# Bfloat16 spreading of the coefficient rows, three state-space arrays left in PSUM, and new orders

**Profiler page.** The page is one execution under the profiler, slowest core; times in us unless marked ns, Lnnn a source line. Parts: engine busy times, 40 slices in busy tenths (PEclk is TensorE's granted clock), DMA queues, the critical chain, the costliest instruction groups (busy, mean ns, idle before and its releaser), DMA issues.

```text
span 739.2 us, 25719 instructions
## 1 busy us (share of the span) xinstructions
PE 649.1 (88%) x11131; PEld 375.6 (51%) x11131; DVE 569.2 (77%) x1078; ACT 519.2 (70%) x964; POOL 361.2 (49%) x317
## 2 busy tenths in 40 slices
PE   2667778989998899999989999898999999999983
PEld 2234445555546466545655465554565645555431
DVE  3879789988796799987698779885989986465451
ACT  1244358787868697778858787777887768878762
POOL 7444667757262727485355354472656563221010
PEclk9989899999999999999999999999999999999996
DMA  4332122122102111202112112221110100000001
GB/s 94 67 69 49 38 65 51 45 46 57 44 10 52 28 44 31 62 22 50 44 26 66 29 43 57 61 48 39 34 29 16 25 17 13 19 2 13 13 12 27
DMA packets 77596, 28.72 MB, mean 39 GB/s; under 512 B 69281, under 2 KB 77473, under 8 KB 77473
## 3 DMA queue, kind: packets, MB, share of 16 engines
q1 hardware_dynamic: 71300, 25.92, 15.4%
q10 hardware_dynamic: 6173, 1.05, 0.8%
HBM read 13.25 MB, written 3.05 MB: 22 GB/s over the span
## 4 chain that ended last, share of the span: by engine, by line
PE 46%; DVE 20%; ACT 14%; DMA 6%; issue 5%; SPq 4%; POOL 2%; ACTq 2%; POOLq 0%; DVEq 0%
PE ring L1244 9%; PE ring L1258 7%; PE ring L1346 5%; PE ring L1359 4%; ACT pm L1048 4%; DVE carry_A L1683 3%; PE ring L1425 2%; SPq L726 2%; PE ring L1231 2%; PE ring L1434 2%; PE ring L1211 2%; DVE hidw L1796 2%; DMA x_C<-x_C 1%; DMA x_B<-x_B 1%; PE ring L1454 1%
## 5 line engine op out<-in xcount | busy, mean ns | idle before, releaser
L1048 ACT ACTIVATE pm<-ring,two_col 93x744 f32<-93x744 f32 x128 | 106.6, 874 | 19.1 <-PE ring L1346 18.4
L908 POOL TENSOR_TENSOR q_exp<-qk,mask_q 128x1488 f32<-128x1488 f32 x16 | 44.3, 2771 | 37.1 <-DVE qk L1741 37.0
L1346 PE MATMUL ring<-q_exp,qk 32*93 32x372 f32 x512 | 56.1, 509 | 4.4 <-ACT yT L1055 0.7
L1796 DVE TENSOR_TENSOR hidw<-hid,ring 128x744 f32<-128x744 f32 x48 | 44.3, 923 | 15.7 <-PE ring L1415 8.1
L886 POOL TENSOR_TENSOR du_A<-delta_A,x_A 128x744 f32<-128x744 f32 x16 | 30.0, 1875 | 53.9 <-ACT delta_A L986 39.2
L1083 ACT ACTIVATE hid<-ring,b_col 128x372 f32<-128x372 f32 x96 | 49.3, 568 | 8.3 <-PE ring L1434 4.5
L1359 PE MATMUL ring<-pm,v 97*32 97x93 f32 x2048 | 53.1, 245 | 0.5 <-ACT pm L1048 0.4
L1090 ACT ACTIVATE hid<-ring,b_col 128x744 f32<-128x744 f32 x48 | 42.3, 881 | 15.1 <-PE ring L1425 10.8
L1359 PEld LDWEIGHTS ring<-pm,v 97*32 97x32 f32 x2048 | 42.1, 110 | 14.2 <-issue 4.9
L893 POOL TENSOR_TENSOR base_A<-base_A,carry_A 128x744 f32<-128x744 f32 x16 | 33.2, 2076 | 32.0 <-DVE carry_A L1695 27.9
L919 POOL CAST gate_part<-gate 93x144 bf16<-93x144 f32 x16 | 5.4, 336 | 83.4 <-DVE gate L1791 83.4
(11 more groups left out here) (349 smaller groups left out, 1839.7 us busy)
## 6 DMA issues: line engine op xcount, KB each, us to landing
xin_A<-in_x_dram SPq DMA_DIRECT2D x62, 93.0 KB
xin_B<-in_x_dram SPq DMA_DIRECT2D x62, 93.0 KB
x_A<-x_A SPq DMA_DIRECT2D x32, 93.0 KB, 2.3
x_B<-x_B SPq DMA_DIRECT2D x32, 93.0 KB, 2.9
x_C<-x_C SPq DMA_DIRECT2D x32, 93.0 KB, 2.2
out_dram<-osb SPq DMA_DIRECT2D x15, 186.0 KB
x_D<-x_D SPq DMA_DIRECT2D x32, 46.5 KB, 2.0
w<-in_L_ffn_expert_w_dram SPq DMA_DIRECT2D x6, 48.0 KB
```

Source lines behind the costliest of these rows:

```text
L1048: a.activation(pm[q % 2][h][0:TOUT].rearrange("m a j n -> m a (j n)"), out_of(f"att.s{q}{h}", g)[0:TOUT, :, 0:COLS], ACT.Square, bias=two_ ...
L1346: ins = mm(o[h][0:TOUT, b, 0:COLS], qk[r:r + 32, 1, q * TOUT:(q + 1) * TOUT], q_exp[r:r + 32, q].rearrange("p j n -> p (j n)"), start=True ...
L1796: tt(hidw[k][:], hid2[:], out_of(f"ffn.g_{k}", g)[:, :, 0:COLS], ALU.mult).then_inc(me, 1)
```

**Old kernel.**

| what | value |
|---|---|
| time, median of 3 runs | 741.2 us (737.34 to 743.2) |
| profiled execution, span | 739.2 us |
| TensorE matmul (PE) | 649.1 us busy, 88% |
| TensorE weight load (PEld), overlaps PE | 375.6 us, 51% |
| VectorE (DVE) | 569.2 us, 77% |
| ScalarE (ACT) | 519.2 us, 70% |
| GpSimd (POOL) | 361.2 us, 49% |
| chain that ended last | PE 46%, DVE 20%, ACT 14%, DMA 6% |

**Reference program.**

```python
def _ssm_layer(x, A_log, Dp, W_dbc, W_dt, b_dt):
    A = -jnp.exp(A_log)
    dbc = jnp.einsum('ble,ce->blc', x, W_dbc)
    delta, Bm, Cm = jnp.split(dbc, [DT_RANK, DT_RANK + N_STATE], axis=-1)
    delta = jax.nn.softplus(jnp.einsum('blr,er->ble', delta, W_dt) + b_dt)
    dA = jnp.exp(delta[..., None] * A)
    dBx = (delta * x)[..., None] * Bm[:, :, None, :]
    ...                                   # h_t = dA_t * h_(t-1) + dBx_t
    y = jnp.einsum('blen,bln->ble', hs, Cm)
    return y + Dp * x
# router
expert_logits = jax.nn.softmax(rh @ router_w2 + router_b2, axis=-1)
top_w, top_i = jax.lax.top_k(expert_logits, TOP_K)
routing_weights = jax.nn.softmax(top_w, axis=-1)
```

**Modification.**

1. The ones matrices `row_back` become bfloat16. POOL splits each unit's coefficient rows into three bfloat16 parts in four small operations ("three"); the reduction makes three copies of each row, a mask keeps one part in each copy, and one bfloat16 matmul over all of them adds the parts up again. The order is now row copy (ScalarE), three (POOL), dpre, b, c (TensorE).
2. b·du is written back into the PSUM bank of b and the scan reads it there; s·du is written back into the bank of s and read there by the next operation. The operands of the scan are multiplied first and added second. The vin tiles share the quad tiles, and those two banks are held until the scan and until "based". 
3. The router's small arrays stay in the bank of ffn.lg until the gate is made.
4. The orders of all five engines and the bank numbers are new. `row_back` is built on VectorE and not on POOL.

```diff
-        row_back = {j: sb(f"row_back_{j}", [P, 2, P]) for j in ("dpre", "b", "c")}
+        row_back = {j: sb(f"row_back_{j}", [P, 2, P], BF16) for j in ("dpre", "b", "c")}
...
         JOBS = {f"{u}.{j}": (2, f"dve {u}.{r}") for u in UNITS
-                for j, r in (("z", "quad"), ("b", "vin"), ("s", "base"), ("c", "carry"))}
+                for j, r in (("z", "quad"), ("b", "scan"), ("s", "based"), ("c", "carry"))}
...
-                 "ffn.rh": (2, "act ffn.rh"), "ffn.lg": (1, "dve ffn.route1"), "ffn.gT": (1, "act ffn.gateT"),
+                 "ffn.rh": (2, "act ffn.rh"), "ffn.lg": (1, "dve ffn.gate"), "ffn.gT": (1, "act ffn.gateT"),
...
+                if s == "three":
+                    need(g_, f"act {u}.row")
+                    need(0, "dve prep.back")
+                    need(g_, f"pe {u}.dpre", f"pe {u}.b", f"pe {u}.c", back=1)
+                    r, hi, left, three = (t_[u][:] for t_ in (rows, rows_hi, rows_left, rows_three))
+                    g.tensor_scalar(hi, r, row_mask[:, 0:1], None, ALU.mult).then_inc(me, 1)
+                    need(g_, f"pool {u}.hi")
+                    g.tensor_tensor(left, r, hi, ALU.subtract).then_inc(me, 1)
+                    need(g_, f"pool {u}.left")
+                    g.tensor_scalar(hi, left, row_mask[:, 1:2], None, ALU.mult).then_inc(me, 1)
+                    need(g_, f"pool {u}.mid")
+                    g.tensor_tensor(three, left, hi, ALU.subtract).then_inc(me, 1)
...
                 elif s in ("dpre", "b", "c"):
-                    need(g, f"act {u}.row")
-                    if g == 0:
-                        pe.wait_ge(sem("spots"), 9)
+                    need(g, f"pool {u}.three")
                     o = bank(g, f"{u}.{s}")
                     chunk = wide // 2
                     for h in range(2):
                         for b in range(2):
                             for to in (0, E):
-                                r = E * b
-                                ins = mm(o[to:to + E, b, h * chunk:(h + 1) * chunk], row_back[s][r:r + E, h, to:to + E],
-                                         rows[u][r:r + E, :], start=True, stop=True, tile_position=(r, to))
+                                r, at = E * b, h * chunk + (512 - wide if s == "b" and b == 0 else 0)
+                                ins = mm(o[to:to + E, b, at:at + chunk], row_back[s][r:r + E, h, to:to + E],
+                                         rows_three[u][r:r + E, :], start=True, stop=True, tile_position=(r, to))
...
                 if s == "vin":
-                    o = made_by("b")
+                    need(g, f"pe {u}.b")
                     need(g, f"pool {u}.du")
-                    tt(halves(vin[u][:, 1:W + 1]), o, halves(du[u][:]), ALU.mult).then_inc(me, 1)
+                    tt(b_made(u, g), b_made(u, g), du[u][:], ALU.mult).then_inc(me, 1)
                 if s == "scan":
...
-                    v.tensor_tensor_scan(carry[u][:], vin[u][:, 0:W], dec[u][:], 0.0, ALU.add, ALU.mult).then_inc(me, 1)
+                    v.tensor_tensor_scan(carry[u][:], dec[u][:], b_made(u, g), 0.0, ALU.mult, ALU.add).then_inc(me, 1)
                 if s == "base":
                     o = made_by("s")
...
-                    tt(halves(base[u][:]), o, halves(du[u][:]), ALU.mult).then_inc(me, 1)
+                    tt(o, o, halves(du[u][:]), ALU.mult).then_inc(me, 1)
                 if s == "based":
...
-                    stt(halves(base[u][:]), xs[u][:, 0::2, :], d_col[:, l:l + 1], halves(base[u][:]), ALU.mult, ALU.add).then_inc(me, 1)
+                    stt(halves(base[u][:]), xs[u][:, 0::2, :], d_col[:, l:l + 1], out_of(f"{u}.s", g)[:, :, 0:wide],
+                        ALU.mult, ALU.add).then_inc(me, 1)
```

More of the change, by code:

```diff
@@ L95, in audio_tower @@
         tick_pool = sb("tick_pool", [1, 2])
-        tick = sb("tick", [1, 13])
+        tick = sb("tick", [1, 14])
         clamp_col = sb("clamp_col", [P, 1])
@@ L106, in audio_tower @@
         row_in = sb("row_in", [P, 16])
-        row_back = {j: sb(f"row_back_{j}", [P, 2, P]) for j in ("dpre", "b", "c")}
+        row_back = {j: sb(f"row_back_{j}", [P, 2, P], BF16) for j in ("dpre", "b", "c")}
+        row_of = sb("row_of", [P, 8, 3])
+        row_more = sb("row_more", [P, 8, 3])
+        row_last = sb("row_last", [P, 8])
+        row_mask = sb("row_mask", [P, 2])
         cols = sb("cols", [P, 4 * LAYERS])
@@ L152, in audio_tower @@
         soft = per_unit("soft")
-        quad = per_unit("quad")
+        quad = per_unit("quad", 1)
         delta = per_unit("delta")
@@ L156, in audio_tower @@
         dec = per_unit("dec")
-        vin = per_unit("vin", 1)
         carry = per_unit("carry")
         base = per_unit("base")
+        vin = quad
         seen = sb("seen", [P, 4, NG])
         rows = {u: sb(f"rows_{u}", [P, WIDE[u] // 2]) for u in UNITS}
+        rows_hi, rows_three = ({u: sb(f"rows_{n}_{u}", [P, WIDE[u] // 2], BF16) for u in UNITS}
+                                         for n in ("hi", "three"))
+        rows_left = {u: sb(f"rows_left_{u}", [P, WIDE[u] // 2]) for u in UNITS}
         gen_w = sb("gen_w", [P, 2, P])
@@ L184, in audio_tower @@
         rh = sb("rh", [P, COLS])
[L185 to L188, removed]
+        oh0 = sb("oh0", [TOUT, GB, NX])
         st = sb("st", [TOUT, 8, GB])
@@ L589, in audio_tower @@
                  "pool ffn.split": ["hi", "mid", "rest", "lo"]}
-        SSM_STEPS = ["sp swap", "pe row", "act row", "dve most", "pe dpre", "act exp", "act ln", "dve delta", "pool du", "act decay",
+        PARTS |= {f"pool {u}.three": ["hi", "left", "mid", "three"] for u in UNITS}
+        SSM_STEPS = ["sp swap", "pe row", "act row", "dve most", "pool three", "pe dpre", "act exp", "act ln", "dve delta", "pool du", "act decay",
                      "pe z", "dve quad", "pe b", "dve vin", "dve scan", "pe s", "dve base", "dve based",
@@ L704, in qk_made, with b_made, router @@
             return out_of("att.qk", g)[:, :, i * COLS // 2:(i + 1) * COLS // 2]
+        def b_made(u, g):
+            return out_of(f"{u}.b", g).rearrange("p b c -> p (b c)")[:, 512 - WIDE[u]:512 + WIDE[u]]
+        def router(g, k):
+            n_at = 64 * ("lg", "pr", "key", "rsum").index(k)
+            o_ = out_of("ffn.lg", g)[0:TOUT, 0]
+            return o_[:, n_at:n_at + GB] if k == "rsum" else o_[:, n_at:n_at + GB * NX].rearrange("m (b e) -> m b e", e=NX)
         def columns(ap, u):
@@ L731, in _ @@
             load(w_bc[:, :, 0, :], W_dbc[:, 1:1 + 2 * NS, :].rearrange("l r e -> r l e"), "first")
-            load(w_c0, W_dbc[:, 1 + NS:1 + 2 * NS, :].rearrange("l r e -> r l e"), "first")
+            load(w_c0[1:NS], W_dbc[:, 2 + NS:1 + 2 * NS, :].rearrange("l r e -> r l e"), "first")
             for i, src in enumerate((W_dbc[:, 0, :], W_dt.rearrange("l e r -> (l r) e"))):
@@ L801, in _ @@
                             pattern=[[-1, P]], channel_multiplier=1).then_inc(sem("ident"), 1)
-            spots = sem("spots")
-            for t_ in row_back.values():
-                g.memset(t_[:], 0.0).then_inc(spots, 1)
-            pool.wait_ge(spots, 3)
-            for i in range(2):
-                for k, t_ in enumerate(row_back.values()):
-                    v_ = t_[:].rearrange("r h (o c) -> r h o c", o=2)
-                    g.affine_select(out=v_, in_=v_, compare_op=ALU.not_equal, fill=1.0, base=-(E * i + 16 * i + k),
-                                    pattern=[[-32, 2], [16 * (2 * i - 1), 2], [0, E]], channel_multiplier=1).then_inc(spots, 1)
-                pool.wait_ge(spots, 6 + 3 * i)
             pool.wait_ge(sem("ident"), 2)
@@ L967, in ssm @@
                     need(g, f"pe {u}.row")
-                    need(g, f"pe {u}.dpre", f"pe {u}.b", f"pe {u}.c", f"dve {u}.most", back=1)
+                    need(g, f"pool {u}.three", f"dve {u}.most", back=1)
                     a.activation(rows[u][:], out_of(f"{u}.row", g)[:, 0, 0:WIDE[u] // 2], ACT.Copy).then_inc(me, 1)
@@ L1071, in experts @@
                     need(g, "dve ffn.shift")
-                    need(g, "dve ffn.diff", back=1)
-                    a.activation(pr[:], lg[:], ACT.Exp).then_inc(me, 1)
+                    lg, pr = (router(g, k) for k in ("lg", "pr"))
+                    a.activation(pr, lg, ACT.Exp).then_inc(me, 1)
                 if s == "topexp":
@@ L1160, in _ @@
             pe.wait_ge(sem("ident"), 2)
+            pe.wait_ge(prep["const"], 13)
             need, me = waiter(pe), done["pe"]
@@ L1249, in ssm @@
                         need(g, f"dve {u}.quad")
-                        w, src = (blk_half if l < LAYERS - 1 else blk)[:], halves(quad[u][:])
+                        w, src = (blk_half if l < LAYERS - 1 else blk)[:], halves(quad[u][:, 1:])
                     elif s == "z":
@@ L1495, in _ @@
                 v.memset(t_[:], 0.0).then_inc(made, 1)
-            dve.wait_ge(made, 12)
+            v.memset(w_c0[0:1], 0.0).then_inc(made, 1)
+            dve.wait_ge(made, 13)
```

(83 more changed lines are left out.)

**Effect.** Faster: a run takes 7.4% less time than it did.

| kernel | median of 4 runs | ratio to before (95% interval) |
|---|---|---|
| before | 740.1 us | 1 |
| after | 685.8 us | 0.926 (0.922 to 0.930) |

The change takes 54 us off. First the kernel after: the busy line and the busy tenths of its page, then the engines of the chain that ended last.

A forecast was written before the change was run, and what follows sets the result against it. TensorE was taken as the bound, busy 93 of 100 us in the middle. Bfloat16 spreading takes some 89 us off it, of which 55 to 60%, 52 us, counts as gained: 689 us, range 662 to 716.

The forecast's parts named there:

- TensorE bounds the middle: In the middle of the kernel TensorE sets the time, busy 93 of 100 us, against VectorE 83, ScalarE 78, POOL 51.
- A bfloat16 matmul of 186 columns at 43 ns, so 151 us of spreading become 62: Spreading matmuls on TensorE: about 105 ns each in float32, some 43 in bfloat16, so TensorE loses some 89 us.
- TensorE and VectorE become equal near 555 us, and no engine is nearly always busy any more: Whole kernel: TensorE falls from 649 to about 560 us, VectorE to about 555, so the two engines balance.
- 55 to 60% of the 89 us is gained, 52 us, and this is the gain of the change: Whole kernel: balanced engines waiting and longer-held banks leave 52 us of TensorE's 89 us saving as time gained.
- Nearly all in the middle: The 52 us gain was placed nearly all in the kernel's 540 us long middle.
- The split lengthens a path that several groups in flight cover: Between row copy and dpre, POOL's four added operations per unit and group lengthen the path; several groups in flight should cover it.
- POOL rises to about 480 us and stays below the others: Whole kernel: the split adds 100 to 140 us to POOL, which reaches about 480 us, less than the other engines.
- Operands in PSUM save about 15 us of VectorE: VectorE's scans: differing times, 2066 against 1760 ns, read as SBUF conflicts with POOL; PSUM operands save about 15 us.
- The strongest way to the other side: Held banks and POOL's place stall units 6 us in each of 16 groups, giving 749 us; slower by over 1%: 0.05.

**Why the time came out as predicted, and the reasons did not.**

The time was forecast at 689 us and is 685.8. The sum behind it was wrong in its parts, and the errors cancelled: the close hit is luck.

**Main cause.** The largest part of the measured gain is that b·du and s·du stay in PSUM, so that VectorE's scan and its operation on s·du have only one tensor in SBUF and no longer block POOL, nor are blocked by it. With the two products put back into SBUF, and everything else of the change kept, the kernel took 762.2 us instead of 685.8, with VectorE at 613.6 us busy instead of 560.9 and POOL at 543.4 instead of 470.6. This holds under the new orders. By themselves, on the old kernel, those orders gained nothing: it took 752.8 us, some 12 us more than before. From there the gain can be followed in steps. The two products and the router's arrays in PSUM took 49.6 us off (703.2 us), bfloat16 in the spreading matmuls 47 us (656.1 us, with the rows cut to one bfloat16 part), and the split, which restores the other two parts, added 30 us (685.8 us).

The Trainium skill, "SBUF — State Buffer", section "Who interferes with whom", states that a VectorE instruction with two SBUF inputs contends with a GpSimd instruction that reads SBUF, one blocking the other for its whole length, and that one with at most one SBUF input, outside VectorE's two-port modes, does not. The traces agree: in the kernel with the products put back into SBUF a scan of 744 columns took 1.69 to 3.22 us, and with one input in PSUM 1.68 to 1.71 us. In one meeting that was read closely, a scan ended 1.55 us after the POOL operation that it had met, which is nearly its whole 1.70 us.

**TensorE bounds the middle.** Held in part: it is busy 93 of 100 us before and after. But it was not the only bound. With float32 spreading and no split, where TensorE has the matmuls of before, the kernel still took only 703.2 us: TensorE's idle time fell by some 27 us (90.1 to 63.5) and its busy time by 11.

**A bfloat16 matmul of 186 columns at 43 ns, so 151 us of spreading become 62.** Nearly: 5.9 us for 128 matmuls is 46 ns, and 149.9 us became 66.8. TensorE's busy time fell by 66 us and not by 89. Spreading gave 83; the other groups of matmuls rose from 605.5 to 615.8 us in sum, and 7 us less of matmul time overlaps between groups. The lower granted clock of the first 120 us (0.85 and 0.81, before 0.94 and 0.91) probably has a part in the rise; that is not shown. In that stretch the profile shows TensorE at both of its clock levels: all of 50 to 60 us was granted 1.2 GHz and all of 100 to 120 us 2.4 GHz, while before the change 50 to 60 us ran at 2.4 GHz. Ahead of that, from 30 to 40 us, TensorE was busy 3.9 of 10 us, before the change 7.4. The Trainium skill, "TensorE: Matmul & The Clock Gate", section "HAM oscillation — how this bites in real kernels", tells of a clock that falls back when TensorE idles between bursts; that fits this stretch, but no run here holds the work fixed and changes only the idle time.

**TensorE and VectorE become equal near 555 us, and no engine is nearly always busy any more.** VectorE came close (560.9 us). TensorE stayed at 583.1 us and is still busy 93 of 100 us in the middle, so it remains the fullest engine there.

**55 to 60% of the 89 us is gained, 52 us, and this is the gain of the change.** This step failed. Bfloat16 in the matmuls alone is worth 40 us with the split in place (725.8 to 685.8) and 47 us without it (703.2 to 656.1), close to the 52. But matmuls and split together net 17 us, and the rest of the 54 us comes from what the prediction priced at nothing or nearly nothing. "Nearly all in the middle" held for about four fifths: some 10 us are gained up to the end of the first group and some 43 us behind it.

**The split lengthens a path that several groups in flight cover.** Failed as well. POOL's own cost was put at 100 to 140 us and is 153. Without the split, with the rows cut to one bfloat16 part and two row tiles per unit, the kernel took 656.1 us, so the split costs 30 us of the 685.8. Other groups cover it only in part: TensorE still waits 26 us for it, and POOL makes up 22% of the chain that ended last, against 1% without the split.

**POOL rises to about 480 us and stays below the others.** The 470.6 us are close, but by two errors that cancel: the four operations of the split add 153 us, and the old operations take 44 us less (some 3 us of that moved to VectorE). Over the whole span POOL is the emptiest of the four, yet in the first 120 us it is the fullest: busy 102.4 us, TensorE 74.5.

**Operands in PSUM save about 15 us of VectorE.** The reading behind it, that the scans of A at 2.07 us against 1.76 for C come from conflicts with POOL, is borne out under the new orders (2.15 us against 1.70 for A with the products in SBUF and in PSUM), and the direction held; the size did not. Against before VectorE's busy time fell by only 8.3 us, but that compares two different orders. Under the new orders the same VectorE work takes 614 us with SBUF operands and 561 us with PSUM operands, 53 us apart. The conflict also has a second side that the prediction left out, POOL: its old operations get faster. Its sum into base_A took 2076 ns in the mean before and takes 1770 ns after:

```profile
L893 POOL TENSOR_TENSOR base_A<-base_A,carry_A 128x744 f32<-128x744 f32 x16 | 33.2, 2076 | 32.0 <-DVE carry_A L1695 27.9
...
L896 POOL TENSOR_TENSOR base_A<-base_A,carry_A 128x744 f32<-128x744 f32 x16 | 28.3, 1770 | 11.4 <-DVE carry_A L1716 11.3
```

**The strongest way to the other side, stalls through the split's place and the held banks, 749 us.** It did not come in the new orders. Its first half is real: with the split put into the old kernel and its old lists, where I placed it, TensorE waited 173 us for the split and the kernel took 939.6 us. Of the second half the kernel after shows little: TensorE's waits that ended with a scan or with the operation on s·du, the new last readers of the two banks, come to 6.7 us in all. The longer-held banks were not tried by themselves.

**Two small sums.** The forecast let the middle, 540 us long, shrink by about 80 us until VectorE is full; at 83% busy the room is about 91 us. The time of the way to the other side is 741.2 + 96 - 89 = 748 us and not 749. Neither changes the forecast.

**What stays open.** The router's arrays in PSUM were not parted from the two products in the step from 752.8 to 703.2 us, nor were the building of the ones matrices on VectorE and a second row tile for C. PSUM residency under the old orders was not tried, so whether it would gain as much there is not known. In the old kernel there was less to remove: VectorE was busy 569 us there, and 613 us for the same work under the new orders with SBUF operands. So a large part of what PSUM residency removes is conflict that the new orders bring. What the new orders are worth with PSUM residency in place was not measured either.

**What to carry to other kernels.**

Before counting what a change takes from the fullest engine, look for one operation whose mean time differs between units of the same shape: scans at 2.07 and 1.76 us here were the sign of VectorE and POOL blocking each other, and the cost sits on both engines. Where both run most of the time and a VectorE instruction reads two tensors in SBUF, try to leave one of them in PSUM; here two such products were worth 76 us. Judge an order of work together with where its operands lie, since here the new orders cost 12 us with SBUF operands. An extra step between a row copy and the matmuls that read it cost 30 us here although several groups were in flight, so price such a step by a kernel without it.

**What the runs showed of the hardware.**

POOL's tensor_scalar with a scalar per partition is slower here than its tensor_tensor: 762 against 541 ns for 186 columns, and 527 against 359 ns for 93 columns in unit D. The two masked products are 58 to 60% of the split's time (24.3 of 41.7 us for A). A copy and subtraction, as in the gate's split (302 and 447 ns for 144 columns), might be a cheaper form where the layout allows it; that was not tried.

A VectorE instruction held up by POOL shows in the profile as a longer instruction and not as idle time: with both products in SBUF VectorE seems busy 80% of 765 us, but 52.7 us of that are more than the same instructions take with the products in PSUM.
